# Routing weights of seven experts carried through device memory, and gelu left in PSUM, in a fused cross-attention and expert kernel

**Trace summary.** The page is one execution under the profiler, slowest core; times in us unless marked ns, Lnnn a source line. Parts: engine busy times, 40 slices in busy tenths (PEclk is TensorE's granted clock), DMA queues, the critical chain, the costliest instruction groups (busy, mean ns, idle before and its releaser), DMA issues.

```text
span 229.8 us, 3400 instructions
## 1 busy us (share of the span) xinstructions
PE 215.6 (94%) x1053; PEld 167.9 (73%) x1053; DVE 189.9 (83%) x444; ACT 172.6 (75%) x383; POOL 111.9 (49%) x104
## 2 busy tenths in 40 slices
PE   6798889999999999999899899999999999999994
PEld 4455768888888877766567677878868888778872
DVE  4799679999899999998999969989879689575562
ACT  2686788999999997868478649587497775777761
POOL 6629544566566563200456422856517374055640
PEclk9999799999999999999999999999999999999999
DMA  6702220122220000000000000100000000010001
GB/s 169 206 1 74 63 61 15 42 60 57 57 60 16 11 11 3 11 11 0 1 3 0 0 0 1 48 0 0 1 0 24 24 0 0 0 35 15 0 0 46
DMA packets 10577, 6.50 MB, mean 28 GB/s; under 512 B 848, under 2 KB 10176, under 8 KB 10560
## 3 DMA queue, kind: packets, MB, share of 16 engines
q1 hardware_dynamic: 9856, 5.96, 9.5%
q10 hardware_dynamic: 704, 0.33, 0.6%
HBM read 4.26 MB, written 1.05 MB: 23 GB/s over the span
## 4 chain that ended last, share of the span: by engine, by line
PE 69%; DVE 7%; ACT 7%; POOL 7%; issue 7%; DMA 1%; DVEq 0%; ACTq 0%; POOLq 0%
PE bank L1074 16%; PE bank L1075 15%; PE bank L1076 15%; PE bank L1130 4%; PE bank L1106 4%; PE bank L1123 4%; PE bank L1124 3%; ACT g_hi L608 3%; PE bank L1290 2%; POOL ln_r L331 2%; ACT work L632 2%; PE bank L1262 1%; DMA x_tok<-in_x_dram 1%; POOL xn_tok L368 1%; PE bank L1144 1%
## 5 line engine op out<-in xcount | busy, mean ns | idle before, releaser
L404 POOL TENSOR_TENSOR g_lo<-work,g_hi 128x512 fp32r<-128x512 f32 x40 | 52.3, 1311 | 69.1 <-ACT g_hi L608 68.8
L608 ACT ACTIVATE g_hi<-work 128x512 fp32r<-128x512 f32 x72 | 45.2, 628 | 14.2 <-DVE work L1052 13.7
L1052 DVE TENSOR_TENSOR work<-work,bank 128x512 f32<-128x512 f32 x64 | 43.4, 681 | 12.0 <-ACT work L632 11.7
L632 ACT ACTIVATE work<-bank 128x512 f32<-128x512 f32 x72 | 42.3, 592 | 12.7 <-PE bank L1076 12.2
L1074 PE MATMUL bank<-g_lo,w_hi 128*128 128x512 f32 x72 | 29.3, 407 | 1.8 <-ACT work L612 0.8
L1074 PE MATMUL bank<-in_lo,w_hi 128*128 128x512 f32 x72 | 30.0, 417 | 0.1
L1075 PE MATMUL bank<-g_hi,w_lo 128*128 128x512 f32 x72 | 28.5, 395 | 0.0
L1075 PE MATMUL bank<-in_hi,w_lo 128*128 128x512 f32 x72 | 28.4, 394 | 0.0
L1076 PE MATMUL bank<-in_hi,w_hi 128*128 128x512 f32 x72 | 28.4, 394 | 0.0
L1076 PE MATMUL bank<-g_hi,w_hi 128*128 128x512 f32 x72 | 28.4, 394 | 0.0
L975 DVE TENSOR_TENSOR g_lo<-work,g_hi 128x512 fp32r<-128x512 f32 x32 | 22.0, 687 | 7.0 <-ACT g_hi L608 6.6
(11 more groups left out here) (160 smaller groups left out, 507.6 us busy)
## 6 DMA issues: line engine op xcount, KB each, us to landing
x_tok<-in_x_dram SPq DMA_DIRECT2D x4, 256.0 KB, 3.3
w_ffn<-in_L_ffn_Wd_dram SPq DMA_DIRECT2D x4, 256.0 KB, 3.0
w_ffn<-in_L_ffn_Wu_dram SPq DMA_DIRECT2D x3, 256.0 KB, 2.8
g_lo<-g_hi SPq DMA_DIRECT2D x12, 64.0 KB, 2.0
out_dram<-h_t SPq DMA_DIRECT2D x3, 256.0 KB, 2.3
w_ffn<-in_L_ffn_W_dram SPq DMA_DIRECT2D x2, 128.0 KB, 2.7
w_ffn<-in_L_ffn_Wu_dram SPq DMA_DIRECT2D x2, 128.0 KB, 2.8
out_dram<-h_t SPq DMA_DIRECT2D x2, 128.0 KB, 1.9
```

Of the source, the lines that this page charges most:

```text
L404: nc.gpsimd.tensor_tensor(g_lo[:, f % HLR, :], gc[:, f % GR, :], g_hi[:, f % HLR, :].bitcast(fp32), ALU.subtract).then_inc(g_lo_ready, 1)
L608: nc.scalar.activation(g_hi[:, f % HLR, :], src[:, f % GR, :], ACT.Copy).then_inc(g_hi_ready, 1)
L632: nc.scalar.activation(g[:, f % GR, :], UP[f % UPR][:], ACT.Gelu).then_inc(gelu_done, 1)
L1052: nc.vector.tensor_tensor(gc[:, f % GR, :], g[:, f % GR, :], CB[e % 2][:], ALU.mult).then_inc(scaled, 1)
```

**Starting point.**

- time, median of 3 runs: 229.39 us (229.06 to 231.41)
- the profiled execution's own time: 231.53 us
- its span in the profile: 229.8 us
- PE busy, share of the span: 215.6 us, 94%
- DVE: 189.9 us, 83%
- ACT: 172.6 us, 75%
- POOL: 111.9 us, 49%
- mean granted TensorE clock: 0.993

**Task.**

```python
x = x + xattn(layernorm(x), ctx)              # three rounds, GRU update
xt = layernorm(x).reshape(T, D)               # T = 2048, D = 128
probs = softmax(xt @ Wg)                      # E = 8 experts
topv, topi = top_k(probs, 2); topv = topv / sum(topv)
cw = zeros((T, E)).at[arange(T)[:, None], topi].set(topv)
h = gelu(einsum('td,edf->tef', xt, Wu))       # F = 256, every expert is computed
y = einsum('tef,efd->ted', h, Wd)
x = x + gelu(xt @ W1) @ W2 + einsum('ted,te->td', y, cw)
```

**Patch.** From the second chunk on, the weights of experts 1 to 7 no longer go through the spreading matmul. The turned weights now have 24 rows (high, low, full); ScalarE copies all 24 from PSUM to SBUF, a transfer stores the eight full rows to device memory, and seven transfers load each row onto all 128 partitions, into space of the fp32 expert weights that is no longer read. Expert 0's weights are still spread by a matmul, into the bank `MID`. The two banks so freed join the three of `up`; gelu writes back into its own bank (except for expert 0), and VectorE multiplies from there. A bank is now held until the multiplication has read it (for f = 0 and 1, until the low half is made). In all chunks `down` now takes the two matmuls that need only the high half first and waits for the low half ahead of the third; `up` for f = 0 does the same.

```diff
...
-        cw = sb("cw", [P, NT, E])
-        cw_hl = sb("cw_hl", [P, NT, 2, E], f32r)
+        cw3 = sb("cw3", [P, NT, 3, E])
+        cw = cw3[:, :, 2, :]
+        cw_rows = sb("cw_rows", [3 * E, S])
+        cw_dram = nc.dram_tensor("cw_dram", [B, E, S], fp32)
+        cw_all = w_ffn[:, 0:E * S].rearrange("p (e s) -> p e s", s=S)
         cw_row = sb("cw_row", [P, B * S], f32r)
 
         g = work[:, 0:GR, :]
...
 
         T, MID, Y = bank[1], bank[2], bank[7]
         UP = [bank[0], bank[3], bank[4]]
+        UP5 = [bank[0], bank[3], bank[4], bank[5], bank[6]]
+        up_bank = lambda c, f: UP[f % UPR] if c == 0 else UP5[(NF * (c - 1) + f) % len(UP5)]
         CB = [bank[5], bank[6]]
         TAIL_T = [bank[0], bank[3], bank[5], bank[6]]
 
...
+            sp.wait_ge(w_lo_ready, LAST + 1)
             for c in range(B - 1):
+                sp.wait_ge(cw_copied, c + 1)
+                sp.dma_start(cw_dram[c + 1], cw_rows[2 * E:3 * E, :]).then_inc(cw_stored, 16)
+                sp.wait_ge(cw_stored, 16 * (c + 1))
+                for e in range(1, E):
+                    if c:
+                        sp.wait_ge(scaled, NX * c + FH * (e + 1))
+                    sp.dma_start(cw_all[:, e, :], cw_dram[c + 1, e:e + 1, :].broadcast_to([P, S])).then_inc(cw_loaded[e], 16)
                 sp.wait_ge(y_added, c + 1)
                 sp.dma_start(out_v[c], y_out[:, c * NT:(c + 1) * NT, :]).then_inc(out_stored, 16)
             for i in range(TAIL):
...
 
             def weight_rows(b):
 
+                if b:
+                    if b > 1:
+                        act.wait_ge(cw_stored, 16 * (b - 1))
+                    nc.scalar.activation(cw_rows[:], MID[0:3 * E, :], ACT.Copy).then_inc(cw_copied, 1)
                 nc.scalar.activation(cw_row[0:2 * E, bass.ds(b * S, S)], MID[0:2 * E, :], ACT.Copy).then_inc(cwrow_ready, 1)
 
             def hidden_high(c, f, wrapped):
...
                     act.wait_ge(down_done, NF * c + f - HLR + 1)
                 if f == 0 and not wrapped:
                     act.wait_ge(xn_done, STEPS)
-                src = gc if f >= FH else g
-                nc.scalar.activation(g_hi[:, f % HLR, :], src[:, f % GR, :], ACT.Copy).then_inc(g_hi_ready, 1)
+                src = gc[:, f % GR, :] if f >= FH else g[:, f % GR, :] if c == 0 else up_bank(c, f)[:]
+                nc.scalar.activation(g_hi[:, f % HLR, :], src, ACT.Copy).then_inc(g_hi_ready, 1)
 
             def copy_y(c):
                 act.wait_ge(down_done, NF * (c + 1))
...
                         expert_input(c + 1)
                     if f == 15 and static != B - 1:
                         gap(c + 1)
-                    if GR <= f < GR + FH:
+                    if GR <= f < GR + FH and c == 0:
                         act.wait_ge(v_lo_ready, len(VLOW) * c + f - GR + 1)
                     act.wait_ge(up_done, NF * c + f + 1)
-                    nc.scalar.activation(g[:, f % GR, :], UP[f % UPR][:], ACT.Gelu).then_inc(gelu_done, 1)
+                    held = c > 0 and not FH <= f < 2 * FH
+                    nc.scalar.activation(up_bank(c, f)[:] if held else g[:, f % GR, :], up_bank(c, f)[:],
+                                         ACT.Gelu).then_inc(gelu_done, 1)
                     if f:
                         if f == 1 or f == 2:
                             act.wait_ge(gelu_done, NF * c + f)
...
 
             def weigh_experts(b, first):
                 dve.wait_ge(gap_ready, b + 1)
-                nc.vector.scalar_tensor_tensor(cw[:], tgap[:], 1.0, half_top[:], ALU.add, ALU.mult).then_inc(cw_chain, 1)
-                dve.wait_ge(cw_chain, 2 * b + 1)
                 if not first:
                     dve.wait_ge(cw_turned, b)
-                nc.vector.tensor_copy(cw_hl[:, :, 0, :], cw[:]).then_inc(cw_chain, 1)
+                nc.vector.scalar_tensor_tensor(cw, tgap[:], 1.0, half_top[:], ALU.add, ALU.mult).then_inc(cw_chain, 1)
+                dve.wait_ge(cw_chain, 2 * b + 1)
+                nc.vector.tensor_copy(cw3[:, :, 0, :].bitcast(f32r), cw).then_inc(cw_chain, 1)
                 dve.wait_ge(cw_chain, 2 * b + 2)
-                nc.vector.tensor_tensor(cw_hl[:, :, 1, :], cw[:], cw_hl[:, :, 0, :].bitcast(fp32),
+                nc.vector.tensor_tensor(cw3[:, :, 1, :].bitcast(f32r), cw, cw3[:, :, 0, :],
                                         ALU.subtract).then_inc(cw_split, 1)
 
...
             def low_half(c, f):
                 dve.wait_ge(g_hi_ready, NF * c + f + 1)
-                src = gc if f >= FH else g
-                nc.vector.tensor_tensor(g_lo[:, f % HLR, :], src[:, f % GR, :], g_hi[:, f % HLR, :].bitcast(fp32),
+                src = gc[:, f % GR, :] if f >= FH else g[:, f % GR, :] if c == 0 else up_bank(c, f)[:]
+                nc.vector.tensor_tensor(g_lo[:, f % HLR, :], src, g_hi[:, f % HLR, :].bitcast(fp32),
                                         ALU.subtract).then_inc(v_lo_ready, 1)
 
             def between(c, f, static):
...
                         if f == 4 and static != B - 1:
                             dve.wait_ge(ln_stats, NT * (B + c + 2))
                         if f % FH == 0:
-                            dve.wait_ge(cw_spread, E * c + e + 1)
+                            if c == 0:
+                                dve.wait_ge(cw_spread, e + 1)
+                            elif e == 0:
+                                dve.wait_ge(cw_spread, E + c)
+                            else:
+                                dve.wait_ge(cw_loaded[e], 16 * c)
 
                         if f < FH + GR:
                             if static != 0:
...
                         else:
                             dve.wait_ge(g_lo_ready, len(GLOW) * c + GLOW.index(f - GR) + 1)
                         dve.wait_ge(gelu_done, NF * c + f + 1)
-                        nc.vector.tensor_tensor(gc[:, f % GR, :], g[:, f % GR, :], CB[e % 2][:],
-                                                ALU.mult).then_inc(scaled, 1)
+                        if c == 0:
+                            nc.vector.tensor_tensor(gc[:, f % GR, :], g[:, f % GR, :], CB[e % 2][:],
+                                                    ALU.mult).then_inc(scaled, 1)
+                        elif e == 0:
+                            nc.vector.tensor_tensor(gc[:, f % GR, :], g[:, f % GR, :], MID[:],
+                                                    ALU.mult).then_inc(scaled, 1)
+                        else:
+                            nc.vector.tensor_tensor(gc[:, f % GR, :], up_bank(c, f)[:], cw_all[:, e, :],
+                                                    ALU.mult).then_inc(scaled, 1)
                     if f - 1 in VLOW:
                         low_half(c, f - 1)
                     between(c, f, static)
...
                 nc.tensor.matmul(dst, w_h, a_l, start=start, stop=False)
                 nc.tensor.matmul(dst, w_l, a_h, start=False, stop=False)
                 return nc.tensor.matmul(dst, w_h, a_h, start=False, stop=stop)
+
+            def high_first(dst, w_h, w_l, a_h, start=True):
+
+                nc.tensor.matmul(dst, w_l, a_h, start=start, stop=False)
+                nc.tensor.matmul(dst, w_h, a_h, start=False, stop=False)
 
             def idle(dst, n):
 
...
             def turn_weights(b):
                 pe.wait_ge(cw_split, b + 1)
                 for j in range(NT):
-                    last = nc.tensor.transpose(MID[0:2 * E, j * P:(j + 1) * P],
-                                               cw_hl[:, j, :, :].rearrange("p a e -> p (a e)").bitcast(fp32), ident[:])
+                    last = nc.tensor.transpose(MID[0:3 * E, j * P:(j + 1) * P],
+                                               cw3[:, j, :, :].rearrange("p a e -> p (a e)"), ident[:])
                 last.then_inc(cw_turned, 1)
 
 
             def up(c, f, first):
                 own = bass.ds(c * S, S)
                 n = slice(f * P, (f + 1) * P)
+                dst = up_bank(c, f)[:]
+                if first:
+                    if f >= UPR:
+                        pe.wait_ge(gelu_done, f - UPR + 1)
+                elif c == 1 and f < UPR:
+                    pe.wait_ge(gelu_done, NF - UPR + f + 1)
+                elif c == 1 and f < len(UP5):
+                    pe.wait_ge(scaled, NX - FH if f == UPR else NX)
+                elif f < len(UP5):
+                    pe.wait_ge(scaled, NX * (c - 1) + NF - len(UP5) + f - FH + 1)
+                elif f - len(UP5) < FH:
+                    pe.wait_ge(v_lo_ready, len(VLOW) * c + f - len(UP5) + 1)
+                elif f - len(UP5) < 2 * FH:
+                    pe.wait_ge(gelu_done, NF * c + f - len(UP5) + 1)
+                else:
+                    pe.wait_ge(scaled, NX * c + f - len(UP5) - FH + 1)
                 if f == 0:
+                    pe.wait_ge(xn_hi_ready, c + 1)
+                    high_first(dst, w_hi[:, n], w_lo[:, n], in_hi[:, own])
                     pe.wait_ge(xn_lo_ready, c + 1)
-                if f >= UPR or not first:
```

(43 more changed lines are left out.)

**Estimate beforehand.** The prediction took TensorE's issue to bound the expert stage: 229.4 us, less 5.0 for spreading matmuls and 0.7 for order, plus 2.5 at chunk boundaries and 0.3 for the memory route, gives 226.5 us, range 224.4 to 229.3.

**After the run.** The edit saved 0.82% of the run time.

The kernel after takes 0.9918 of the time before, 95% interval [0.9889, 0.9946]: 0.8% faster, 1.9 us (1.2 to 2.5). The ratio is taken from the runs within 1.5% of the fastest of their kernel; the medians of all 17 runs each are 228.58 us and 230.26 us. The forecast 226.5 us is 2.9 us under 229.4; the gain measured is a third smaller. The class given the highest chance, faster by over 1%, did not come about.

What follows compares the result with a forecast made beforehand.

Steps and rivals of the forecast that it cites:

- The class given the highest chance, faster by over 1%: Whole kernel: the outcome class of a time more than 1% below before, given a chance of 0.58.
- The 21 spreading matmuls: Expert stage, seven in each of three chunks: removing them saves 0.24 us each on TensorE, 5.0 us in all.
- Taking the high-half matmuls first: Expert stage: it removes part of TensorE's small waits for low halves, about 0.7 us.
- The second row copy: ScalarE's chain at three chunk boundaries: adds about 0.6 us each; with 0.24 us unsaved for expert 1's spread, 2.5 us.
- The route through memory: Store and load before expert 1's multiplication: up to 1 us late, charged 0.3 us in all.
- Gelu and multiplication only swap their operands: Expert stage: PSUM and SBUF operands trade places, changing each operation by no more than a few hundredths.
- The sum: Whole kernel: 229.4 - 5.0 - 0.7 + 2.5 + 0.3 = 226.5 us.

**Why the prediction had the direction right and the gain half too large.**

The forecast was 226.5 us, 2.9 us less; the kernel became 1.9 us faster (0.9918 of the time before, interval 0.9889 to 0.9946), within the range given, but short of the 1% that had the highest chance. The main cause of the outcome: TensorE, which bounds the expert stage, no longer issues the 21 spreading matmuls. With them left out of the old kernel and nothing else changed, the part of the trace from the second attention step (34 us) to the end became 2.8 us shorter (192.8 against 195.6 us); the whole change shortens it by 2.9 us, all of it in the expert stage. The other parts of the change nearly cancel there: the new order of matmuls gives 1.3 us, a second row copy takes 1.5 us. About 1.0 us of the 2.9 is lost again outside the stage, and most or all of this loss goes away when the store and the loads are left out.

- *The 21 spreading matmuls are worth 5.0 us, or 4.3 without the three that stand where a chunk passes to the next.* Mis-sized: 2.8 us. The distance of 0.24 us each was right, and so was that the spread of expert 1, just ahead of TensorE's wait at such a passage, is worth nothing: without it the passage, from the start of a chunk's last down matmul to the start of the next one's first, took 2.29 us, against 2.30. But the matmuls inside a chunk paid in full only in the last chunk (1.34 us for six). In the third chunk they paid 1.05 and in the second 0.44, where VectorE is busy 27.35 of 30.20 us. There TensorE caught up with the low halves and with the next chunk's norm, work of VectorE and GpSimd: its weight loads' waits for them rose from 1.0 to 2.7 us. I took a TensorE at 20.00 of 20 us for one that nobody else could hold; how close VectorE stood behind it was in the same row (18.76 of 20).
- *Taking the high-half matmuls first is worth 0.7 us.* Too small: with the old order put back in the new kernel the part from 34 us on took 1.3 us more (194.0 against 192.7 us); the new order alone in the old kernel saved 1.0 us (194.6 against 195.6). So most of it comes with or without the spreading matmuls, and 0.3 us only once they are gone.
- *The second row copy costs 0.6 us at each passage.* Right mechanism, 0.5 us in size. With one copy in place of two, each passage was 0.45 us shorter (2.51 against 2.96) and the part from 34 us on 1.5 us (191.1 against 192.7 us, each rounded). What counted for these operations in a row on ScalarE is the distance from start to start (0.49 us), not the 0.59 us that one takes. A passage is a chain: turned weights, row copies, eight ScalarE operations in a row, copy of y, first down. TensorE waits at its end, and the added copy cost nearly its full distance each time.
- *The route through memory costs 0.3 us.* In the stage it cost nothing: without store and loads the same part took 192.6 us. The store was through at most 1.48 us after its issue (166.69 to 168.17), where I had counted 2.0. The first load landed 3.3 us after its issue, at 171.5 us, and the multiplication of 172.22 waited for gelu. The Trainium skill, "DMA: Bandwidth & Descriptors", section "Anatomy of one DMA — SWDGE (gpsimd) path", has a fixed cost of about 2.0 us for a transfer issued by GpSimd; the 16 KB store here, on SyncE's queue, took less. Outside the stage the route does seem to cost something, which I had put at nothing: without store and loads the runs at a mean clock of 1.00 took 226.15 to 226.62 us, against 226.83 to 227.56 for the whole change.
- *Gelu and multiplication only swap their operands.* Right. In chunks 2 to 4 gelu into PSUM took a mean of 582 ns against 593 into SBUF before, the multiplication 685 against 682. The Trainium skill, "ScalarE: Activation LUTs", section "Step-by-step: what each stage is for", says that ScalarE's way to PSUM is faster than to SBUF. The trace agrees by 11 ns in these means, but not in each case: the four of the new kernel's gelus into SBUF that the same stretch holds, all following another operation without a gap, took 571 ns.
- *The sum.* For the stage it came out at the forecast 2.9 us, by luck, since errors cancel: 1.5 us too much for the matmuls against 0.6 too little for the order, 0.3 too much for the copies and 0.3 for the transfers. The parts measured give 2.8 + 1.3 - 1.5 = 2.6 us; the remaining 0.3 us, of which the five banks may be a part, wasn't isolated. The measured time gained only 1.9 us. The missing 1.0 us lies outside the stage. Runs at a mean clock of 0.996 or more have spans of 227.2 to 227.8 us before and 225.0 to 225.5 after, 2.2 us less, and time minus span is 1.75 us before and about 2.0 after. So about 0.7 us goes into the part ahead of 34 us and 0.25 us out of the span. Without the store and the loads both mostly go away (spans of 224.4 to 224.8 us, time minus span 1.75 to 1.82). An operation of VectorE that starts at 21.28 us before starts at 22.01 with the whole change and at 21.52 without the transfers. In all four traced kernels with the broadcast loads, the context tokens arrive later (the operation that waits for them starts at 7.05 to 7.43 us) than in the four without (6.46 to 6.91 us). Yet the loads are issued only from 136 us on, and added alone to the old kernel they left time minus span at 1.75 us, with spans some 0.3 us longer and a time of 1.0015 [0.9968, 1.0063] of before. So the loss goes with the transfers in the new kernel, but by what way it comes stays open.

**What to carry to other kernels.**

When the bounding engine gives up work in the middle of a pipeline, price it by how near the next engine stands in that very stretch: here a matmul was worth its full 0.24 us where VectorE was busy 13.8 of 21.9 us, and a third of that where it was busy 27.4 of 30.2. Look for the chain at which the stages pass over; there 0.5 us of added ScalarE work cost 0.5 us each time, and one copy for both readers (with the stored weights rounded) took 1.5 us off the stage. Where an operand of a sum comes late, put its matmul last: on the old kernel that alone took 1.0 us off, against 2.8 us for the 21 removed matmuls. And look outside the stage that was changed: transfers that cost nothing where they ran went with about 1 us lost elsewhere.

**What the runs showed of the hardware.**

- Seven loads of 256 KB each, one row of 2 KB spread over 128 partitions, issued within 3.2 us: a median of 4.9 us to landing each (3.1 to 5.5), beside a TensorE and a VectorE that are busy nearly all the time, and neither slowed: the multiplication kept its 685 ns, and the trace from 34 us on its length within 0.1 us.
- In a row on ScalarE, two 512-element copies out of PSUM start 0.49 us apart though each is shown with 0.57 to 0.59 us. ScalarE's copy of a high half took 571 ns when it read a PSUM bank (4 of them) and 625 ns when it read SBUF (47).
- Time minus span was 1.7 to 1.8 us in all runs of the old kernel, in those with the transfers added, and in those of the new kernel without its store and loads (to 1.82), but mostly 1.9 to 2.1 us in the runs of the new kernel with them. No run here explains it.
